# Self-attention with quantised operands: the two score halves in two row groups, the scaled maximum on GpSimd instead of ScalarE

### What does this kernel compute?

```python
def _fq(x, delta, zp, n_bits):
    xi = _round_ste(x / delta) + zp
    xq = jnp.clip(xi, 0.0, 2.0 ** n_bits - 1.0)
    return (xq - zp) * delta

def _attn(x, ctx, wq, wk, wv, wo, bo, dq, dk, dv, dw):
    ...
    sim = jnp.einsum('bhid,bhjd->bhij', _fq(q, dq, 128.0, 8), _fq(k, dk, 128.0, 8)) * SCALE
    attn = jax.nn.softmax(sim, axis=-1)
    out = jnp.einsum('bhij,bhjd->bhid', _fq(attn, dw, 0.0, 8), _fq(v, dv, 128.0, 8))
    out = out.transpose(0, 2, 1, 3).reshape(b, n, D)
    return out @ wo + bo
...
h1 = _ln(x, ln1_g, ln1_b)
x = _attn(h1, h1, a1_wq, a1_wk, a1_wv, a1_wo, a1_bo, d_q1, d_k1, d_v1, d_w1) + x
```

### What was edited?

- Queries get a copy QR whose partition halves (64 and 64) are exchanged, and the keys of the second half of each batch are kept exchanged. SyncE makes both by DMAs while q, k and v are formed. The second matmul of a step so reads another group of 32 rows than the first, two groups on.
- `nms` is formed by GpSimd, in its stream two heads ahead of the head that it rounds, instead of by ScalarE just ahead of the exponentials.
- The values come six steps behind the scores instead of five.
- VectorE's loop over the q, k, v chunks is unrolled.

```diff
-LAG = 5
+LAG = 6
...
+        QR = et_all.bitcast(BF16).rearrange("p (k n) -> p k n", k=DC)
+        KS = [W[n][:].rearrange("p k n -> p (k n)").bitcast(BF16).rearrange("p (k n) -> p k n", k=DC) for n in ("L0_xattn_Wq", "L0_xattn_Wo")]
...
+            def swap_halves(dst, src, done):
+
+                for lo, hi in ((0, P // 2), (P // 2, 0)):
+                    sp.dma_start(dst[lo:lo + P // 2], src[hi:hi + P // 2]).then_inc(signal(done), 16)
+
+            for n in range(NCH):
+                sp.wait_ge(signal("a_q"), 6 * n + 2 * DC)
+                cols_of = slice(n * R, (n + 1) * R)
+                swap_halves(QR[:, :, cols_of], QT1[:, :, cols_of], f"sa_swap{n // CB}")
+                if n % CB == CB - 1:
+                    for u in range(2):
+                        swap_halves(KM[u][:, :, cols_of], KS[u], f"sa_swap{n // CB}")
...
+            def sa_shift(k):
+                i = k % SAB
+                pool.wait_ge(signal("sa_max"), k + 1)
+                if k >= SAB:
+                    pool.wait_ge(signal("sa_exp"), k - SAB + 1)
+                g.tensor_scalar(nms[:, i:i + 1], nmx[:, i:i + 1], sim_scale[:, 0:1], 0.0, ALU.mult, ALU.add).then_inc(signal("sa_nms"), 1)
...
+            for k in range(2):
+                sa_shift(k)
             for k in range(T * H):
+                if k + 2 < T * H:
+                    sa_shift(k + 2)
                 sa_round(k)
...
             def sa_scores(k):
                 t, h = divmod(k, H)
                 half, j, u = h // HH, h % HH // 2, h % 2
-                rows_of = slice(j * 2 * HD, (j + 1) * 2 * HD)
+                if k % (TB * H) == 0:
+                    pe.wait_ge(signal(f"sa_swap{t // TB}"), 16 * 2 * (CB + 2))
                 if k >= len(SC):
                     pe.wait_ge(signal("sa_exp"), k - len(SC) + 1)
-                for c in range(2):
-                    at = t // TB * S + c * 512
-                    mm = pe.matmul(SC[k % len(SC)][:, c, :], QT1[rows_of, half, t * P:(t + 1) * P], KM[u][rows_of, half, at:at + 512],
+                for c, q in enumerate((QT1, QR)):
+                    at, group = t // TB * S + c * 512, (j + 2 * c) % NJ
+                    rows_of = slice(group * 2 * HD, (group + 1) * 2 * HD)
+                    mm = pe.matmul(SC[k % len(SC)][:, c, :], q[rows_of, half, t * P:(t + 1) * P], KM[u][rows_of, half, at:at + 512],
                                    start=True, stop=True)
...
             def sa_exponentials(k):
                 i = k % SAB
-                act.wait_ge(signal("sa_max"), k + 1)
-                s.activation(nms[:, i:i + 1], nmx[:, i:i + 1], ACT.Copy, scale=sim_scale[:, 0:1]).then_inc(signal("sa_nms"), 1)
                 act.wait_ge(signal("sa_nms"), k + 1)
...
             def qkv_chunk(n):
...
-                    if i < 2:
-                        dst, odd = [x[:, h, n * R:(n + 1) * R] if isinstance(n, int) else x[:, h, bass.ds(n * R, R)] for x in (KM if i else (QT1, QT1))]
+                    if i == 0:
+                        dst = QT1[:, h, n * R:(n + 1) * R]
+                    elif i == 1 and n % CB == CB - 1:
+                        if n >= CB:
+                            dve.wait_ge(signal("sa_swap0"), 16 * 2 * (CB + 2))
+                        dst, odd = [x[:, h, :] for x in KS]
+                    elif i == 1:
+                        dst, odd = [x[:, h, n * R:(n + 1) * R] for x in KM]
...
-            dve_chunks(qkv_chunk)
+            for n in range(NCH):
+                qkv_chunk(n)
```

More of the change, by code:

```diff
@@ L1272, in qkv_chunk @@
             def qkv_chunk(n):
-                if not isinstance(n, int):
+                if n == 1:
                     dve.wait_ge(signal("m_x"), T)
                     dve.wait_ge(signal("rstd"), 8)
-                if not (isinstance(n, int) and n == NCH - 1):
+                if n < NCH - 1:
                     qkv_input(n + 1)
@@ L1281, in qkv_chunk @@
                     st = stage(u)
-                    if i < 2:
-                        dst, odd = [x[:, h, n * R:(n + 1) * R] if isinstance(n, int) else x[:, h, bass.ds(n * R, R)] for x in (KM if i else (QT1, QT1))]
+                    if i == 0:
[6 more added lines that the diff above has]
+                        dst, odd = [x[:, h, n * R:(n + 1) * R] for x in KM]
                     else:
                         t = n * CT + 2 * h
-                        dst = (V1[:, t:t + 2, :] if isinstance(t, int) else V1[:, bass.ds(t, 2), :]).rearrange("p t d -> p (t d)")
+                        dst = V1[:, t:t + 2, :].rearrange("p t d -> p (t d)")
                     v.tensor_scalar(st, st, -ROUND, -128.0, ALU.add, ALU.max).then_inc(signal("a_cl"), 1)
```

### What did one profiled run look like?

One profiled execution on the slowest core, in us unless ns is written; L12 is line 12 of the kernel. 1 busy time (PEld: TensorE's weight loads), 2 busy tenths in 40 slices (PEclk: granted clock), 3 DMA queues, 4 the chain that ended last, 5 costly groups with the idle time before them and its releaser, 6 DMA issues.

```text
span 1244.2 us, 21487 instructions
## 1 busy us (share of the span) xinstructions
PE 1061.8 (85%) x8007; PEld 615.0 (49%) x8007; DVE 791.1 (64%) x1168; ACT 734.0 (59%) x1432; POOL 572.2 (46%) x509
## 2 busy tenths in 40 slices
PE   4898966899899998788888898888984766899998
PEld 3676745677666665232333333333332544465565
DVE  2887885888612135788888888888872999412211
ACT  3665645666522224799999989999982564311110
POOL 3445543775300010477777777777774764100000
PEclk8998988999999999755555555555556786899999
DMA  5520001110000010498999898999890000000000
GB/s 169 142 67 7 6 5 48 40 52 2 2 1 1 0 68 0 77 170 153 158 165 158 162 158 156 159 163 162 159 159 17 1 1 1 1 17 1 17 17 17
DMA packets 298976, 88.89 MB, mean 71 GB/s; under 512 B 283067, under 2 KB 297341, under 8 KB 298621
## 3 DMA queue, kind: packets, MB, share of 16 engines
q1 hardware_dynamic: 298877, 87.58, 36.8%
HBM read 15.68 MB, written 4.19 MB: 16 GB/s over the span
## 4 chain that ended last, share of the span: by engine, by line
PE 47%; ACT 24%; DVE 14%; issue 8%; POOL 3%; DMA 2%; SPq 2%; DVEq 0%; POOLq 0%; ACTq 0%
ACT hT L1019 16%; PE MP L699 9%; PE SP L821 9%; PE SP L720 4%; PE MP L588 4%; PE MP L644 4%; ACT nms L1015 3%; DVE nmx L1303 3%; DVE sm L1161 3%; DVE mx L1145 3%; PE SP L748 2%; PE TP L624 2%; PE MP L794 2%; PE SP L770 2%; PE MP L658 2%
## 5 line engine op out<-in xcount | busy, mean ns | idle before, releaser
L463 POOL TENSOR_SCALAR E<-hT,rrec,inv 128x1024 uint8<-128x1024 f32 x256 | 306.2, 1196 | 156.4 <-DVE rrec L1309 149.3
L1303 DVE TENSOR_REDUCE nmx<-SP 128x1 f32<-128x1024 f32 x171 | 208.7, 1222 | 8.6 <-PE SP L770 7.2
L1019 ACT ACTIVATE hT<-SP,nms,sim_scale 128x1024 f32<-128x1024 f32 x171 | 205.8, 1203 | 5.6
L780 PEld LDWEIGHTS MP<-V,A 128*128 128x128 f16 x2048 | 78.9, 106 | 204.5 <-DMA A<-E 102.8
L1145 DVE TENSOR_REDUCE mx<-SP 128x16 f32<-128x1232 f32 x64 | 91.5, 1430 | 75.4 <-PE SP L605 47.4
L388 POOL TENSOR_TENSOR E<-E,rec 128x1232 f32<-128x1232 f32 x32 | 72.0, 2248 | 87.6 <-DVE rec L1166 69.9
L821 PE MATMUL SP<-XT,big 128*128 128x512 f32 x256 | 110.6, 593 | 1.5 <-ACT XT L890 1.5
L780 PE MATMUL MP<-V,A 128*128 128x16 f16 x2048 | 97.9, 177 | 12.7 <-DMA A<-E 12.5
L388 POOL TENSOR_TENSOR hT<-hT,rec 128x1232 f32<-128x1232 f32 x32 | 71.9, 2248 | 79.9 <-DVE rec L1166 62.9
L1303 DVE TENSOR_REDUCE nmx<-TP 128x1 f32<-128x1024 f32 x85 | 103.8, 1221 | 3.7 <-PE TP L770 3.7
L1019 ACT ACTIVATE hT<-TP,nms,sim_scale 128x1024 f32<-128x1024 f32 x85 | 102.3, 1203 | 2.8
(11 more groups left out here) (204 smaller groups left out, 1942.7 us busy)
## 6 DMA issues: line engine op xcount, KB each, us to landing
A<-E SPq DMA_TRANSPOSE x256, 3.3
X<-in_x SPq DMA_DIRECT2D x4, 512.0 KB, 7.9
big<-in_L_xattn_W SPq DMA_DIRECT2D x2, 1024.0 KB, 9.6
scratch<-AT SPq DMA_DIRECT2D x4, 512.0 KB, 2.9
A<-scratch SPq DMA_DIRECT2D x2, 1024.0 KB, 5.3
big<-in_L_xattn_ff_w SPq DMA_DIRECT2D x1, 2048.0 KB, 9.4
out<-X SPq DMA_DIRECT2D x4, 512.0 KB, 2.9
w_L_xattn_ff_w<-in_L_xattn_ff_w SPq DMA_DIRECT2D x1, 1024.0 KB, 10.3
```

Source lines behind the costliest of these rows:

```text
L463: g.tensor_scalar(RN_low[:, i, :], EX[:, i, :], rrec[:, i:i + 1], inv[:, 3:4], ALU.mult, ALU.mult).then_inc(signal("sa_rn"), 1)
L780: mm = pe.matmul(MP[:, t % 2, h * HD:(h + 1) * HD], PF[:, k % SAB, c, :], V1[:, t // TB * TB + c, h * HD:(h + 1) * HD], start=c == 0, stop ...
L1019: s.activation(EX[:, i, :], SC[k % len(SC)].rearrange("p a n -> p (a n)"), ACT.Exp, bias=nms[:, i:i + 1], scale=sim_scale[:, 0:1], accum_o ...
L1303: v.tensor_reduce(nmx[:, i:i + 1], SC[k % len(SC)].rearrange("p a n -> p (a n)"), AX, ALU.max, negate=True).then_inc(signal("sa_max"), 1)
```

### How long did it take before?

| | before |
|---|---|
| median of 3 runs | 1247.24 us |
| profiled execution | 1245.92 us, span 1244.2 us |
| PE busy | 1061.8 us (85%) |
| DVE busy | 791.1 us (64%) |
| ACT busy | 734.0 us (59%) |
| POOL busy | 572.2 us (46%) |

### What happened to the run time?

The edit saved 1.0% of the run time.

The kernel after takes 1233.59 us (median of 4 runs, 1232.94 to 1235.99) against 1246.93 us before (median of 4): ratio 0.9896, 95% interval 0.9879 to 0.9913. It is faster by 13.3 us, less than half of the 28 us forecast, and within the stated range.

What follows compares the result with a forecast made beforehand. The prediction took GpSimd and the DMA engines to limit the self-attention step. 256 steps, each 0.12 us shorter, give 30 us less, with 1 to 2 us back for the tail: 1219 us, range 1200 to 1241.

Steps and rivals of the forecast that it cites:

- The 0.13 us a step that the tiles add mostly goes, since ScalarE and TensorE can catch up: Self-attention steps: the excess of 0.13 us a step over the steady pitch mostly goes, leaving 1.53 us a step.
- the term of 30 us: Self-attention stage: 256 steps, each 0.12 us shorter, take 30 us off the kernel.
- ScalarE sets the pace at 1.51 us, so taking its 0.28 us away leaves it slack: Steady self-attention steps: ScalarE's exponential and scaling set 1.51 us; without the scaling, 0.28 us, about 1.31 us is left.
- GpSimd's floor of 1.45 to 1.50 us: Self-attention steps: GpSimd's rounding of 1.20 us, the new operation estimated at 0.20 us and waits give 1.45 to 1.50 us.
- The DMA engines' floor of 1.45 to 1.50 us: Self-attention steps: transposes of 0.262 MB at 161 to 170 GB/s, scaled by the DMA share, need 1.45 to 1.50 us.
- The halves overlap in different row groups: Score matmuls on TensorE: the two halves run together, so a pair falls from 1.03 us towards 0.6 us.
- The exchanges of q and k lie hidden under the q, k, v stage: Stage forming q, k, v: the half exchanges lie under it, where the DMA share is 0.12.
- The 1 to 2 us set aside for the longer tail: End of the kernel: a longer tail gives back 1 to 2 us of the gain.
- A late transpose that holds GpSimd and so ScalarE: Self-attention, strongest way to slower: late transpose holds rounding, next shift, ScalarE; 1260 us at 1.70 us a step; slower: chance 0.08.

### Why the prediction had the direction and missed the size

**Main cause.** The gain of 13.3 us comes from the two row groups. With them alone, and the scaling left on ScalarE, the kernel took 1233.03 us, as much as with the whole change (1233.59 us); with the scaling on GpSimd alone it took 1247.14 us, the time of the kernel before (1246.93 us). Both of these kernels keep the lag of six and the unrolled loop, so the second shows that these with the scaling bring nothing either. The overlapped score pair takes 0.60 instead of 1.03 us, and in steady running nothing waits for it. It counts once for each of the tiles, behind the output projection of 2.08 us on TensorE: the slow step there fell from 2.64 to 1.81 us with the row groups alone, and 16 steps from 26.42 to 25.61 us. Over 15 tiles that is about 12 us.

**"The 0.13 us a step that the tiles add mostly goes, since ScalarE and TensorE can catch up": this is the step that failed.** A tile added about 2.2 us to its 16 steady steps before, and 1.4 us after, or 0.09 us a step: of the 0.13 us about a third went. Slack on ScalarE and TensorE catches nothing up while a cycle of waits runs at full length through the other engines. The two steps in which ScalarE handles the output (0.36 and 0.27 us over the pitch) did vanish with the scaling on GpSimd, but GpSimd's addition of the bias, 0.72 us, which had fitted into its idle time before, now cost 0.59 us in their place. That is why the scaling alone came out at zero. So the stage took 1.60 us a step (407.5 us for 255 steps) where 1.53 us was forecast, and the term of 30 us for it was 12.8 us.

**"ScalarE sets the pace at 1.51 us, so taking its 0.28 us away leaves it slack": half right, and the root of the failed step.** ScalarE had no idle time at this pitch, but a cycle of waits had the same length, and the prediction did not look for one: exponential of head j, its reciprocal on VectorE, the maximum of head j+2 queued behind that reciprocal, the scaling of that maximum, the exponential of j+2. It is 3.03 us for two heads, 1.51 us a head, before and after. Moving the scaling from ScalarE (0.28 us) to GpSimd (0.27 us) changes the engine of one link and not the length. Both limits had to go: with the reciprocal taken one head later and GpSimd scaling, the pitch fell to 1.41 us and the kernel to 1219.59 us; with the reciprocal later and ScalarE scaling it stayed at 1.51 us and 1233.59 us. That the steady pitch would hardly fall was forecast, but on other grounds: GpSimd and the DMA engines were to hold it, and the cycle did.

**GpSimd's floor of 1.45 to 1.50 us: too high.** Its new operation took 0.267 us, not 0.20, yet its two operations repeat every 1.40 us without a gap once the cycle is cut.

**The DMA engines' floor of 1.45 to 1.50 us: did not act at 1.51 us, and was not tested below it.** With half of each transpose left out, the kernel after took 1231.33 us at an unchanged pitch. With the cycle cut, steady steps of 1.40 us do run below the floor, but only for part of a tile: over the whole stage that kernel took 1.54 us a step (393.3 us for 255 steps) with the DMA engines busy for a share of 1.00 at 174 GB/s, and its GpSimd waited 5.2 us for transposes. So for a mean over many steps the floor may hold; no run settles it.

**The halves overlap in different row groups: right.** 0.60 us for the pair was measured, as forecast. The Trainium skill says the same in "TensorEngine Tiling (Array Packing)", section "Key Properties": different tiles can run their weight loads and matmuls in parallel. This case's trace agrees: the matmuls of the two groups start within 0.01 us of each other.

**The exchanges of q and k lie hidden under the q, k, v stage: right.** The steps began no later than before (510.42 against 511.05 us). The DMA share of 0.12 given for that stage is that of 480 to 520 us, whose last 9 us belong to the steps; from 488 to 510 us of the kernel before it was 0.00. The 1 to 2 us set aside for the longer tail were not seen clear of its scatter (0.6 us in one pair of profiles).

**A late transpose that holds GpSimd and so ScalarE: did not happen in this kernel.** GpSimd waited for transposes for 1.3 us in the whole stage. It did happen with the reciprocal one head later: one wait of 1.02 us made a step 2.45 us long. Where GpSimd does not scale, such waits cost little: with the row groups alone it waited 12.0 us for transposes, and the kernel took 1233.03 us.

Still open is how the 0.8 us of a tile splits between the earlier start of the projection and the shorter pair behind it; by the durations each should give about 0.4 us, but no run takes them apart. Nor does any run cut the cycle and keep one row group, or go back to the lag of five.

### What carries over to other kernels?

An engine without idle time is one limit; before giving its work away, follow one item round the loop, through every engine's own order of instructions, and see whether it returns to the same engine in the same time. If it does, moving a link to another engine gives nothing by itself; here it paid only once the order that closes the loop was changed too, by taking the reciprocal one head later. The next limit then showed: waits for transposes, which had cost next to nothing, lengthened single steps. And a shorter operation that nothing waits for in steady running can still pay where a long one, here the projection, has used up the lead.

### What was not expected of the hardware?

- An operation of GpSimd on 128 x 1 elements with scale read from a tile took 0.267 us, more than one of the same name on 128 x 8 elements in another place, 0.202 us.
- Over 393 us of the stage the DMA share was 0.97 at 168 GB/s in the kernel after, and halving the transposes (0.43 at 84 GB/s in one stretch of 40 us) did not move the pitch. With the reciprocal one head later it was 1.00 at 174 GB/s, and single waits for a transpose, of up to 1.02 us, lengthened steps.
- The granted clock stayed at 0.50 of full speed (the 1.2 GHz level) in these stretches whether TensorE was busy for 35 or for 26 of 40 us.
